# Masked self-attention of a decoder's second block: scores computed once and transposed on TensorE, against scores computed in both layouts

## The chip, the cores and the metric

The kernel runs on one core of one Trainium2 chip. The metric is the device time of one execution in microseconds, the median of several runs. A profiled execution of the same program gives the trace from which all rows below are read.

## The reference, cut to what matters

The program is a two-layer decoder over x of shape (4, 256, 128): in each layer attention, cross attention to a context of 1601 positions, and a feed-forward part. The second layer's cross attention block calls `_mha` twice, first masked from x to itself (`a1`), then from x to the context (`a2`). The part that matters is the masked call, with 16 heads of D = 32:

```python
a = jax.nn.softmax(jnp.einsum('bhsd,bhtd->bhst', q, k) * D ** (-0.5), axis=-1)
if causal:
    s, t = (a.shape[-2], a.shape[-1])
    mask = (jnp.arange(t)[None, :] > jnp.arange(s)[:, None]).astype(a.dtype)
    a = a * mask
o = jnp.einsum('bhst,bhtd->bhsd', a, v)
```

The softmax runs over all 256 keys; the mask (key t later than query s) multiplies the probabilities afterwards and nothing is normalised again. So every score enters the sums, but of the four 128x128 blocks of a head only three enter the product with v: queries 0 to 127 with keys 0 to 127 (upper triangle), queries 0 to 127 with keys 128 to 255 (whole), queries 128 to 255 with keys 128 to 255 (upper triangle).

## The kernel before, in words

The program is a sequence of stages, each with its own blocks of instructions per engine and semaphores between them; a stage begins when the one before has ended. The masked attention is `stage_narrow` (L1336), called once in `decoder` with the name `ta1`, so its tiles are `ta_...` in the trace. Its inputs are on the chip already: `a1q` and `a1k` hold the queries and keys transposed, 32 rows per head and four heads in the 128 partitions, `a1v` the values with keys in the partitions. It issues no DMA. The stage ahead of it is `stage_project_resident`; the next instructions of any weight behind it are those of `stage_output`. In between `decoder` starts the load of later weights (`stage_begin_load`).

The work is cut into 16 slices of four heads (4 batches by 4 groups). All matmul results go to eight PSUM banks, `ps[:, 0..7, 512]`. For one slice:

- `plain_scores` (L1384), for each of two pairs of heads: four float32 matmuls with 32 contraction rows and 256 columns, queries in the partitions of the result, banks 0 and 1. VectorE takes the maximum of each query over its keys (`maxima`, L1445, 128x1024).
- `split` (L1455, L1457): VectorE writes the negated maximum as two bfloat16 numbers, `ta_negm`; `shift_rows` (L1393) transposes them on TensorE into bank 7, and ScalarE copies them to `ta_shiftT` (L1500).
- `transposed_scores` (L1403, L1406): the scores a second time, with keys in the partitions, and the shift added by a small matmul; four banks, 2 to 5.
- `exponent` (L1493): one ScalarE exponential of 128x2048 into `ta_prob`.
- `masks` (L1466): two VectorE products of 128x512 with `keep_kq`, the triangle of ones.
- `weigh` (L1417, L1421, L1425): the products with v, of 128 columns, four heads abreast in four 32-column tiles, and the column sums as products with a matrix of ones, of 256 columns. All go to bank 6.
- `results` (L1506, L1507, L1509): ScalarE takes the logarithm of the sums, copies the products, and makes the inverse as an exponential; VectorE multiplies the two into the output (`divide`, L1472).

The order of each engine's work is written out by hand as a loop over the slices with offsets: TensorE handles the transposed scores of slice s + 1, plain scores of s + 3, shift rows of s + 2 and the products of s in one iteration. Each step waits for the semaphore of its input and of the buffer it overwrites. In the trace, a float32 matmul stands as two records (two passes); the transposes of other stages (L2731, L258) are float32 matmuls against an identity, 128x128.

Of the kernel before, what the change touches and what calls it, by code (L numbers as in the profile page):

```python
# [22 lines left out]
F32 = mybir.dt.float32  # L23
# [6 lines left out]
P = 128  # L30
# [1262 lines left out]

def stage_project_resident(nc, k, units, vsrc, vw, vv):
# [39 lines left out]


def stage_narrow(nc, k, name, scale, q, kk, vv, out):  # L1336


    NS, G, D = B * 4, 4, 32
    (scores, scores_read, negmax, shift_t, shift_in, st_ready, exp_done, probs_used, out_read, logged, inverted, divided,  # L1340
     masked, vec) = (k.sems[n] for n in (
         "scores", "scores_read", "negmax", "shift_t", "shift_in", "st_ready", "exp_done", "probs_used", "out_read", "act",
         "inverted", "divided", "masked", "vec"))

    with ExitStack() as ctx:
        def sb(n, shape, dtype=F32):
            return ctx.enter_context(nc.sbuf_tensor(name + "_" + n, shape, dtype))

        prob = sb("prob", [P, 2, G, 2, N])
        pm = sb("pm", [P, 2, 2, G, P])  # L1350
        onesb = sb("onesb", [P, P], BF16)
        shiftT = sb("shiftT", [P, 2, N], BF16)
        negm = sb("negm", [P, 2, 2, G, D], BF16)
        mx = sb("mx", [P, 2, G, 2])
        sums = sb("sums", [P, 2, 2 * N])
        inv = sb("inv", [P, 2, N])

        def head(g):
            return slice(D * g, D * g + D)

        with nc.Block() as block:
            @block.gpsimd
            def _(g_):
                g_.memset(negm[:, :, :, :, :], 0.0)

            @block.vector
            def _(v):
                v.memset(onesb[:, :], 1.0)

            @block.scalar  # L1370
            def _(a):
                a.preload_act_table_set(EXP_LN)

        with nc.Block() as block:
            @block.tensor
            def _(pe):
                def plain_scores(s, pair):
                    b, j = divmod(s, 4)
                    if s > 0 or pair > 0:
                        pe.wait_ge(scores_read.s, scores_read.at(2 * s + pair))  # L1380
                    for qt in range(2):
                        for h in range(2):
                            g = 2 * pair + h
                            ins = pe.matmul(k.ps[:, h, qt * N:(qt + 1) * N], q[head(g), j, b * N + qt * P:b * N + (qt + 1) * P],  # L1384
                                            kk[head(g), j, b * N:(b + 1) * N], start=True, stop=True)
                    ins.then_inc(scores.s, 1)

                def shift_rows(s):
                    pe.wait_ge(negmax.s, negmax.at(s + 1))
                    pe.wait_ge(shift_in.s, shift_in.at(s))  # L1390
                    for qt in range(2):
                        for g in range(G):
                            ins = pe.matmul(k.ps[head(g), 7, qt * P:(qt + 1) * P], negm[:, s % 2, qt, g, :],  # L1393
                                            k.identb[:, :], start=True, stop=True)
                    ins.then_inc(shift_t.s, 1)

                def transposed_scores(s):
                    b, j = divmod(s, 4)
                    pe.wait_ge(exp_done.s, exp_done.at(s))
                    pe.wait_ge(shift_in.s, shift_in.at(s + 1))  # L1400
                    for t in range(2):
                        for g in range(G):
                            pe.matmul(k.ps[:, 2 + g, t * N:(t + 1) * N], kk[head(g), j, b * N + t * P:b * N + (t + 1) * P],  # L1403
                                      q[head(g), j, b * N:(b + 1) * N], start=True, stop=False)
                        for g in range(G):
                            ins = pe.matmul(k.ps[:, 2 + g, t * N:(t + 1) * N], onesb[D * g:D * g + 2, :],  # L1406
                                            shiftT[D * g:D * g + 2, s % 2, :], start=False, stop=True)
                    ins.then_inc(st_ready.s, 1)

                def weigh(s):  # L1410
                    b, j = divmod(s, 4)
                    pe.wait_ge(masked.s, masked.at(2 * s + 2))
                    pe.wait_ge(out_read.s, out_read.at(s))
                    for t in range(2):
                        for g in range(G):
                            w = vv[:, 2 * b + t, j * P + g * D:j * P + (g + 1) * D]
                            ins = pe.matmul(k.ps[head(g), 6, t * P:(t + 1) * P], w, pm[:, s % 2, t, g, :],  # L1417
                                            start=(t == 0), stop=(t == 0), skip_group_check=True)
                    for g in range(G):
                        w = vv[:, 2 * b + 1, j * P + g * D:j * P + (g + 1) * D]  # L1420
                        ins = pe.matmul(k.ps[head(g), 6, 0:P], w, prob[:, s % 2, g, 1, 0:P], start=False, stop=True,  # L1421
                                        skip_group_check=True)
                    for t in range(2):
                        for g in range(G):
                            ins = pe.matmul(k.ps[head(g), 6, N:2 * N], k.ones[:, 0:D], prob[:, s % 2, g, t, :],  # L1425
                                            start=False, stop=(t == 1), skip_group_check=True)
                    ins.then_inc(probs_used.s, 1)

                for s in range(-3, NS):
                    if 0 <= s + 1 < NS:  # L1430
                        transposed_scores(s + 1)
                    if s + 3 < NS:
                        plain_scores(s + 3, 0)
                    if 0 <= s + 2 < NS:
                        shift_rows(s + 2)
                    if s >= 0:
                        weigh(s)
                    if s + 3 < NS:
                        plain_scores(s + 3, 1)

            @block.vector
            def _(v):
                def maxima(s, pair):
                    v.wait_ge(scores.s, scores.at(2 * s + pair + 1))
                    v.tensor_reduce(mx[:, s % 2, 2 * pair:2 * pair + 2, :],  # L1445
                                    k.ps[:, 0:2, :].rearrange("p h (q n) -> p h q n", q=2), AX.X,
                                    ALU.max).then_inc(scores_read.s, 1)

                def split(s):
                    v.wait_ge(scores_read.s, scores_read.at(2 * s + 2))  # L1450
                    if s > 1:
                        v.wait_ge(shift_t.s, shift_t.at(s - 1))
# [1829 lines left out]
```

## Time and profile before

| | |
|---|---|
| median of the runs | 2134.96 us (2133.04, 2134.96, 2138.66) |
| the profiled execution | 2131.44 us |
| span of its instructions | 2129.5 us |
| mean granted clock of TensorE | 0.854 |
| TensorE busy | 1559.2 us (73% of the span) |
| VectorE busy | 1151.1 us (54%) |
| ScalarE busy | 888.5 us (42%) |
| POOL busy | 635.2 us (30%) |

The time of an execution is a little longer than the span, which runs from the first recorded instruction to the end of the last. The busy times are sums over the whole program, whose stages differ in what bounds them; the stage in question is a small part of it. The granted clock is given as a share of full speed: 1.00 is 2.4 GHz, 0.50 is 1.2 GHz.

### The profile page before, as it was taken

The page shows a single profiled execution, that of the slowest core. Times are in us where ns is not written, and L with a number is a line of the kernel's source. Part 1 is how long each engine was busy: PE and PEld are TensorE (multiplying, and loading weights), DVE is VectorE, ACT ScalarE, POOL GpSimd, SP SyncE. Part 2 cuts the span into 40 slices and gives each one's busy share as a digit, 9 for nine tenths or more (in the row PEclk, how much of TensorE's full clock was granted, in tenths as well). Part 3 has the DMA queues.
Part 4 walks back from the last instruction along what each step waited for, and adds up shares of the span by engine and source line. Part 5 has one row for each costly group of instructions (what it writes and reads, how often), then busy time and mean ns, then how long its engine had stood idle before and what let it go on. Part 6 is the DMA issues. An engine that isn't in the chain of part 4 may idle for free. (4 is left out here: it accounts for less than half of the span.)

```text
span 2129.5 us, 41568 instructions
## 1 busy us (share of the span) xinstructions
PE 1559.2 (73%) x15933; PEld 913.5 (43%) x15933; DVE 1151.1 (54%) x2306; ACT 888.5 (42%) x1518; POOL 635.2 (30%) x520
## 2 busy tenths in 40 slices
PE   3683584499999722969899588548888888989726
PEld 1452354133333422944456255313444444444525
DVE  2573584588887135549542457335555555555144
ACT  1351362177777421311354235223545455555304
POOL 2011113000000052727444000112455445545215
PEclk8896796599999855979999779756999999999857
DMA  8523312322120070210000000031121212211202
GB/s 219 135 74 84 90 55 67 80 42 38 36 39 15 1 264 0 79 32 0 1 1 2 0 2 2 21 109 33 43 54 32 53 32 51 52 32 25 79 11 58
DMA packets 118170, 108.87 MB, mean 51 GB/s; under 512 B 21888, under 2 KB 100904, under 8 KB 117224
## 3 DMA queue, kind: packets, MB, share of 16 engines
q1 hardware_dynamic: 115560, 101.43, 18.2%
q0 software_dynamic: 2432, 4.99, 0.9%
q8 instruction: 121, 1.98, 0.4%
q14 instruction: 57, 0.47, 0.1%
HBM read 58.64 MB, written 27.99 MB: 41 GB/s over the span
## 5 line engine op out<-in xcount | busy, mean ns | idle before, releaser
L1806 DVE TENSOR_REDUCE ta_mxp<-ps 128x1 f32<-128x401 f32 x512 | 264.3, 569 | 264.7 <-PE ps L1721 261.9
L2225 DVE TENSOR_REDUCE ac_mxp<-ps 128x2 f32<-128x802 f32 x256 | 239.7, 986 | 63.0 <-PE ps L2148 61.2
L2251 ACT ACTIVATE w<-ps 128x512 f32<-128x512 f32 (+1 forms) x416 | 215.1, 604 | 89.6 <-PE ps L2164 76.7
L1829 ACT ACTIVATE ta_prob<-ps 128x2048 f32<-128x2048 f32 (+1 forms) x112 | 196.5, 1755 | 120.6 <-PE ps L1761 120.6
L2148 PE MATMUL ps<-kflat,ac_qb 48*128 48x401 bf16 x512 | 111.6, 360 | 52.4 <-DMA kflat<-kd 27.5
L1757 PE MATMUL ps<-qxf,ta_k 32*128 32x256 f32 (+1 forms) x1664 | 133.6, 405 | 12.8 <-ACT ta_shiftT L1847 9.2
L1721 PE MATMUL ps<-ta_kb,ta_qb 96*128 96x401 bf16 x512 | 130.4, 355 | 13.4 <-DMA ta_kb<-ta_kh 12.7
L1893 POOL TENSOR_TENSOR yT<-ta_prob 128x1024 f32<-128x1024 f32 x40 | 94.0, 2351 | 138.5 <-ACT ta_prob L1829 117.4
L2164 PE MATMUL ps<-ac_qb,kflat 50*128 50x256 bf16 x768 | 123.7, 280 | 12.2 <-ACT w L2251 4.9
L1893 POOL TENSOR_TENSOR z<-ta_prob 128x1024 f32<-128x1024 f32 x40 | 94.1, 2353 | 107.1 <-ACT ta_prob L1829 87.4
L2184 PE MATMUL ps<-w,vflat 128*32 128x256 f32 (+1 forms) x1664 | 121.0, 408 | 0.5 <-ACT w L2251 0.5
L1777 PE MATMUL ps<-ta_prob,ta_vs 128*32 128x256 f32 (+1 forms) x1664 | 116.8, 388 | 0.0
L2281 POOL TENSOR_TENSOR oc<-ac_sums,ac_inv 128x512 f32<-128x512 f32 x8 | 10.3, 1293 | 326.6 <-ACT ac_inv L2265 326.6
L1757 PEld LDWEIGHTS ps<-qxf,ta_k 32*128 32x128 f32 (+1 forms) x1664 | 65.8, 183 | 59.2 <-issue 36.1
L2164 PEld LDWEIGHTS ps<-ac_qb,kflat 50*128 50x128 bf16 x768 | 46.7, 96 | 96.3 <-ACT w L2251 71.4
L680 PE MATMUL ps<-a_kb,a_qb 96*128 96x128 bf16 (+1 forms) x256 | 45.8, 255 | 53.5 <-DMA a_kb<-k 51.8
L1221 DVE TENSOR_REDUCE a_mx<-ps 128x2 f32<-128x512 f32 x64 | 41.2, 686 | 74.4 <-PE ps L1162 74.4
L1721 PEld LDWEIGHTS ps<-ta_kb,ta_qb 96*128 96x128 bf16 x512 | 35.9, 99 | 104.0 <-DVE ta_mxp L1806 47.6
L829 DVE TENSOR_REDUCE a_mx<-ps 128x2 f32<-128x512 f32 (+1 forms) x96 | 64.5, 675 | 28.9 <-PE ps L683 23.7
L240 ACT ACT_TABLE_LOAD x13 | 16.7, 1283 | 143.1 <-PEq L974 76.3
L999 DVE TENSOR_TENSOR x<-ps,x 128x512 f32<-128x512 f32 x10 | 6.9, 692 | 127.1 <-PE ps L987 127.1
L2148 PEld LDWEIGHTS ps<-kflat,ac_qb 48*128 48x128 bf16 x512 | 35.4, 95 | 86.2 <-DVE ac_mxp L2225 49.4
(367 smaller groups left out, 3479.3 us busy)
## 6 DMA issues: line engine op xcount, KB each, us to landing
ta_kb<-ta_kh SPq DMA_DIRECT2D x128, 100.1 KB
ta_kb<-ta_kl SPq DMA_DIRECT2D x64, 100.1 KB
kflat<-kd SPq DMA_DIRECT2D x32, 150.1 KB
v<-p_vt SPq DMA_DIRECT2D x16, 256.0 KB, 3.2
a_vs<-v SPq DMA_DIRECT2D x32, 128.0 KB, 2.7
e_wi<-in_e_in SPq DMA_DIRECT2D x1, 4096.0 KB, 13.4
e_wd<-in_e_down SPq DMA_DIRECT2D x2, 2048.0 KB, 16.0
kd<-c_part SPq DMA_DIRECT2D x36, 100.0 KB, 2.3
```

Of the source, the lines that this page charges most:

```text
L829: v.tensor_reduce(o, i, AX.X, ALU.max).then_inc(scores_read.s, 1)
L1721: pe.matmul(bank[:, 0:401], qb[:, s % 2, g, qt * P:(qt + 1) * P], kb[:, s % 2, g, c * 400:c * 400 + 401], start=True, stop=True).then_inc( ...
L1757: pe.matmul(k.ps[0:rows, 2 + g, (t % 2) * N:(t % 2 + 1) * N], k32[r, s % 4, t * P:t * P + rows], q[r, part(s), cols], start=True, stop=False)
L1777: ins = pe.matmul(o, w, prob[0:rows, n % 3, g, (t % 2) * N:(t % 2 + 1) * N], start=(t == 0 and not ones), stop=(t == KT_CTX - 1), skip_gro ...
L1806: v.tensor_reduce(mxp[:, qt * G + g, c:c + 1], k.ps[:, turns.bank(slot), 0:401], AX.X, ALU.max).then_inc(scores_read.s, 1)
L1829: a.activation(prob[0:rows, n % 3, :, 0:w], k.ps[0:rows, 2:6, 0:w], ACT.Exp, scale=scale).then_inc(exp_done.s, 1)
L1893: g_.tensor_tensor(both[m % 2].rearrange("p (g n) -> p g n", g=G), prob[:, n % 3, :, 0:N], prob[:, n % 3, :, N:2 * N], ALU.add).then_inc(a ...
L2148: ins = pe.matmul(k.ps[:, 2 * (m % 2) + half, 0:401], qb[r, s % NB, gg, qt * P:(qt + 1) * P], kb[r, s % NB, gg, c * 400:c * 400 + 401], st ...
L2164: ins = pe.matmul(bank[:, t * N:(t + 1) * N], kb[r, s % NB, g // 2, t0:t0 + P], qb[r, s % NB, g // 2, :], start=True, stop=True)
L2184: ins = pe.matmul(k.ps[32 * g:32 * g + 32, 7, c0:c0 + N], vflat[0:rows, a0:a0 + 32], prob[0:rows, slot(s, u), cols:cols + N], start=(t == ...
L2225: v.tensor_reduce(mxp[:, :, j // 4, j % 4], k.ps[:, 2 * (m % 2):2 * (m % 2) + 2, 0:401], AX.X, ALU.max).then_inc(scores_read.s, 1)
L2251: a.activation(prob[0:rows, slot(s, u), :], k.ps[0:rows, 4 + n % 3, :], ACT.Exp, scale=scale).then_inc(exp_done.s, 1)
```

## The change

`stage_narrow` is taken out. A new `stage_turned` takes its call; it knows three kinds of mask, and here it is called with "after". It works through 32 pairs of heads instead of 16 slices of four. Per pair:

- `plain_scores`: the same four matmuls, into banks 0 and 1 or 2 and 3 in turn.
- `maxima`: the maximum as before, then `negm` as float32, one number per query and head.
- `exponent`: four ScalarE exponentials of 128x256, queries in the partitions, with the negated maximum as a bias and the row sum as a second output (`accum_out`).
- `invert` (VectorE, reciprocal of the sums), then POOL scales the probabilities in place by it, four times 128x256.
- `turn`: per head three 128x128 transposes of the scaled probabilities into one of banks 4 to 6. The three blocks are those that the mask leaves.
- `move` (VectorE): one 128x384 product per head from PSUM to `pt`, times `kept`, which holds ones for the whole block and the triangle twice.
- `weigh`: per head two products with v, of 256 and 128 columns, two 32-column tiles abreast, into bank 7; ScalarE copies bank 7 to the output once per two pairs.

There is no shift row, no column sum by matmul, no logarithm and no second set of scores. `prob` has four buffers per pair, `pt` six per head. For `mask="after"` all moves go to VectorE (`by_act` is empty).

```diff
+def blocks_of(mask):
...
+    return dict(cols=512, q=((0, 0, 2), (1, 256, 2)), turned=((0, 1, 0), (1, 1, 128), (0, 0, 256)),
+                weigh=((1, 0, 256, 0), (0, 256, 128, 0)))
...
+def stage_turned(nc, k, name, rows, D, scale, mask, q, kk, val, out, home=None):
...
+    NS = B * H // G
+    NP = NS * PG
+    RP, RT = 4, 6
...
+                    v.memset(kept[:, 0:P], 1.0)
+                    v.tensor_copy(kept[:, P:3 * P].rearrange("p (n c) -> p n c", n=2),
+                                  k.keep_kq[:, :].unsqueeze(1).broadcast_to([P, 2, P]))
...
+                def plain_scores(i):
+                    if i > 1:
+                        pe.wait_ge(exped.s, exped.at(i - 1))
...
+                    for qt, c, n in lay["q"]:
+                        for h in range(2):
+                            b, j, g, r = head(2 * i + h)
+                            qs = q[r:r + D, j, b * N + qt * P:b * N + (qt + 1) * P]
+                            bank = k.ps[:, 2 * (i % 2) + h, :]
+                            ins = pe.matmul(bank[:, c:c + n * P], qs, kk[r:r + D, j, b * N:b * N + n * P],
+                                            start=(mask != "causal"), stop=True, skip_group_check=True)
+                    ins.then_inc(scores.s, 1)
+
+                def turn(i):
+                    pe.wait_ge(scaled.s, scaled.at(i + 1))
+                    for h in range(2):
+                        u = 2 * i + h
+                        if u > 2:
+                            pe.wait_ge(*mover(u - 3))
+                        for qt, t, c in lay["turned"]:
+                            c0 = at_q[qt][0] + t * P
+                            ins = pe.transpose(k.ps[:, 4 + u % 3, c:c + P], prob[:, i % RP, h, c0:c0 + P], k.ident[:, :])
+                        ins.then_inc(turned.s, 1)
+
+                def weigh(i):
+                    s, p = divmod(i, PG)
+                    if p == 0:
+                        pe.wait_ge(stored.s, stored.at(s))
+                    for h in range(2):
+                        pe.wait_ge(*mover(2 * i + h))
+                    for n, (t, c, w, o) in enumerate(lay["weigh"]):
+                        for h in range(2):
+                            b, j, g, r = head(2 * i + h)
+                            ins = pe.matmul(k.ps[r:r + rows, 7, o:o + w], val(b, t, j, g),
+                                            pt[:, (2 * i + h) % RT, c:c + w], start=(n == 0), stop=(n == 1),
+                                            skip_group_check=True)
+                    ins.then_inc(weighed.s, 1)
+
+                for i in range(NP + 4):
+                    if i < NP:
+                        plain_scores(i)
+                    if 0 <= i - 3 < NP:
+                        turn(i - 3)
+                    if 0 <= i - 4 < NP:
+                        weigh(i - 4)
...
+                def maxima(i):
+                    v.wait_ge(scores.s, scores.at(i + 1))
+                    banks = k.ps[:, 2 * (i % 2):2 * (i % 2) + 2, :]
...
+                        ins = v.tensor_reduce(mx[:, i % 2, :, :], banks.rearrange("p h (q n) -> p h q n", q=2), AX.X,
+                                              ALU.max)
+                    ins.then_inc(maxed.s, 1)
+                    v.wait_ge(maxed.s, maxed.at(i + 1))
+                    v.tensor_scalar(negm[:, i % 2, :, :], mx[:, i % 2, :, :], -scale, None, ALU.mult).then_inc(negmax.s, 1)
+
+                def move(u):
+                    if u >= RT:
+                        v.wait_ge(weighed.s, weighed.at((u - RT) // 2 + 1))
+                    v.wait_ge(turned.s, turned.at(u + 1))
+                    bank = k.ps[:, 4 + u % 3, 0:TW]
+                    if mask == "after":
+                        v.tensor_tensor(pt[:, u % RT, :], bank, kept[:, :], ALU.mult).then_inc(moved_v.s, 1)
...
+                def invert(i):
+                    v.wait_ge(exped.s, exped.at(i + 1))
+                    if i > 1:
+                        v.wait_ge(scaled.s, scaled.at(i - 1))
+                    v.reciprocal(inv[:, i % 2, :, :], sums[:, i % 2, :, :]).then_inc(inverted.s, 1)
...
+                for i in range(NP + 5):
+                    if i < NP:
+                        maxima(i)
+                    for u in (2 * i - 6, 2 * i - 5):
+                        if u in by_vec:
+                            move(u)
+                    if 0 <= i - 1 < NP:
+                        invert(i - 1)
...
+                def exponent(i):
+                    a.wait_ge(negmax.s, negmax.at(i + 1))
+                    if i > 1:
+                        a.wait_ge(inverted.s, inverted.at(i - 1))
+                    if i >= RP:
+                        a.wait_ge(turned.s, turned.at(2 * (i - RP) + 2))
+                    for h in range(2):
+                        for qt, c, n in lay["q"]:
+                            ins = a.activation(prob[:, i % RP, h, c:c + n * P], k.ps[:, 2 * (i % 2) + h, c:c + n * P], ACT.Exp,
+                                               bias=negm[:, i % 2, h, qt:qt + 1], scale=scale,
+                                               accum_out=sums[:, i % 2, h, qt:qt + 1])
+                    ins.then_inc(exped.s, 1)
...
+                def store(s):
+                    a.wait_ge(weighed.s, weighed.at((s + 1) * PG))
+                    a.activation(out[:, s * N:(s + 1) * N], k.ps[:, 7, 0:N], ACT.Copy).then_inc(stored.s, 1)
+
+                for i in range(NP + 5):
+                    if 0 <= i - 5 < NP and (i - 5) % PG == PG - 1 and mask == "after":
+                        store((i - 5) // PG)
+                    for u in (2 * i - 6, 2 * i - 5):
+                        if u in by_act:
+                            move(u)
+                    if i < NP:
+                        exponent(i)
+
+            @block.gpsimd
+            def _(g_):
+                for i in range(NP):
+                    g_.wait_ge(inverted.s, inverted.at(i + 1))
+                    for h in range(2):
+                        for qt, c, n in lay["q"]:
+                            o = prob[:, i % RP, h, c:c + n * P]
+                            ins = g_.tensor_scalar(o, o, inv[:, i % 2, h, qt:qt + 1], None, ALU.mult)
+                    ins.then_inc(scaled.s, 1)
...
-def stage_narrow(nc, k, name, scale, q, kk, vv, out):
...
-                        stage_narrow(nc, k, "t" + unit, 32 ** -0.5, qs, ks, vv, oo)
+                        stage_turned(nc, k, "t" + unit, 32, 32, 32 ** -0.5, "after", qs, ks,
+                                     lambda b, t, j, g: vv[:, 2 * b + t, j * P + g * 32:j * P + (g + 1) * 32], oo)
```

## Rows read from the trace of the kernel before

**Rows 1.** Windows of the stage: us, busy us (instructions) per engine, granted clock, DMA.

```profile
core 0: us, PE busy (x) PEld busy (x) DVE busy (x) ACT busy (x) POOL busy (x), PEclk, DMA share, GB/s
...
1227.20:1238.40 11.20, 5.62 (x32) 3.26 (x32) 4.33 (x7) 1.67 (x2) 0.53 (x1) 0.69 0.01 1
1238.40:1254.00 15.60, 14.58 (x140) 9.99 (x140) 8.05 (x12) 4.30 (x4) 0.00 (x0) 0.50 0.00 1
1254.00:1330.50 76.50, 69.74 (x1244) 47.70 (x1240) 58.03 (x95) 45.11 (x75) 0.00 (x0) 0.99 0.01 2
```

**Rows 2.** Lines by form, 1227 to 1331 us: count | busy us, mean ns | idle before.

```profile
L1445 DVE TENSOR_REDUCE ta_mx<-ps 128x4 f32<-128x1024 f32 x32 | 39.2, 1224 | 25.7 <-PE ps L1384 25.2
L1466 DVE TENSOR_TENSOR ta_pm<-ta_prob,keep_kq 128x512 f32<-128x512 f32 x32 | 20.6, 685 | 2.8 <-ACT ta_prob L1493 2.8
L1472 DVE TENSOR_TENSOR a1o<-ta_sums,ta_inv 128x256 f32<-128x256 f32 x16 | 6.7, 417 | 2.8 <-ACT ta_inv L1509 2.8
L1507 ACT ACTIVATE ta_sums<-ps 128x256 f32<-128x256 f32 x16 | 6.1, 379 | 0.0
L1455 DVE TENSOR_SCALAR ta_negm<-ta_mx 128x8 bf16<-128x8 f32 x16 | 2.9, 184 | 0.6
```

**Rows 3.** Timeline of TensorE, 1229 to 1254 us: start, duration (us), work.

```profile
1229.17 1.13 PE L1384 MATMUL ps<-a1k,a1q 32*128 32x256 f32 x8 [2.59 <-PEq L1361]
...
1235.02 2.07 PE L1384 MATMUL ps<-a1k,a1q 32*128 32x256 f32 x8 [1.32 <-DVE ta_mx L1445]
1237.03 0.40 PE L1393 MATMUL ps<-identb,ta_negm 128*32 128x128 bf16 x8
...
1250.82 1.07 PE L1417 MATMUL ps<-ta_pm,a1v 128*32 128x128 f32 x16
...
1252.10 1.92 PE L1425 MATMUL ps<-ta_prob,ones 128*32 128x256 f32 x16
1253.96 0.80 PE L1384 MATMUL ps<-a1k,a1q 32*128 32x256 f32 x2
```

**Rows 4.** Timeline late in the stage, ScalarE and VectorE.

```profile
1314.86 1.88 ACT L1493 ACTIVATE ta_prob<-ps 128x2048 f32<-128x2048 f32 x1 [1.15 <-PE ps L1406]
...
1320.12 1.88 ACT L1493 ACTIVATE ta_prob<-ps 128x2048 f32<-128x2048 f32 x1 [1.15 <-PE ps L1406]
...
1330.01 0.43 DVE L1472 TENSOR_TENSOR a1o<-ta_sums,ta_inv 128x256 f32<-128x256 f32 x1 [2.50 <-ACT ta_inv L1509]
```

**Rows 5.** Timeline of TensorE at transposes of other stages.

```profile
854.00 3.32 PE L2731 MATMUL ps<-ident,c_both 128*128 128x128 f32 x13 [0.66 <-ACT c_rows L2789]
...
857.91 2.34 PE L2747 MATMUL ps<-e_xT,e_w 128*128 128x128 f32 x12 [0.17 <-DVE e_xT L2822]
...
1348.36 1.94 PE L258 MATMUL ps<-ident,z 128*128 128x128 f32 x8 [6.43 <-PEq L213]
```

**Rows 6.** Windows at those transposes, columns as in the first group.

```profile
850.00:854.00 4.00, 3.27 (x14) 2.48 (x14) 0.81 (x1) 2.39 (x4) 2.62 (x3) 0.50 0.07 20
854.00:858.00 4.00, 3.81 (x16) 2.88 (x16) 0.44 (x2) 2.71 (x5) 3.09 (x4) 0.50 0.27 68
858.00:860.00 2.00, 2.00 (x12) 2.00 (x13) 1.25 (x3) 1.71 (x3) 1.70 (x2) 0.63 0.41 139
1348.00:1351.00 3.00, 1.94 (x8) 1.57 (x8) 1.51 (x3) 0.00 (x0) 0.00 (x0) 0.50 0.00 0
```

**Rows 7.** Lines by form of other stages, nearest operations.

```profile
L1814 DVE TENSOR_SCALAR ta_negm<-ta_mx 128x8 bf16<-128x8 f32 x16 | 17.3, 1080 | 0.8 <-DVE ta_mx L1809 0.3
...
L2976 DVE RECIPROCAL affinity_best<-affinity_best 128x8 f32<-128x8 f32 x1 | 0.2, 203 | 0.0
...
L1031 ACT ACTIVATE fenc<-ps,col 128x256 f32<-128x256 f32 x1 | 0.5, 473 | 7.1 <-PE ps L1025 7.1
...
L1279 POOL TENSOR_TENSOR o<-xT,w 128x256 f32<-128x256 f32 x32 | 23.2, 725 | 43.9 <-ACT w L1257 43.8
...
L2961 POOL COPY keep<-x 128x1024 f32<-128x1024 f32 x2 | 2.1, 1038 | 17.2 <-ACTq L2957 9.0 <-POOLq L213 8.2
```

More of the change, by code:

```diff
@@ L1291, in stage_wide @@
         s_.passed(n_)
+def blocks_of(mask):
+    if mask is None:
+        return dict(cols=512, q=((0, 0, 2), (1, 256, 2)), turned=((0, 0, 0), (1, 0, 128), (0, 1, 256), (1, 1, 384)),
+                    weigh=((0, 0, 512 // 2, 0), (1, 256, 256, 0)))
+    if mask == "causal":
+        return dict(cols=384, q=((1, 0, 2), (0, 256, 1)), turned=((0, 0, 0), (1, 0, 128), (1, 1, 256)),
+                    weigh=((0, 0, 256, 0), (1, 256, 128, 128)))
+    return dict(cols=512, q=((0, 0, 2), (1, 256, 2)), turned=((0, 1, 0), (1, 1, 128), (0, 0, 256)),
+                weigh=((1, 0, 256, 0), (0, 256, 128, 0)))
```

233 lines of the change are left out of this document (70 added, 163 removed).

## Prediction

> **What bounds the kernel now.** I read the windows first, because the change touches one stage of a long kernel: the masked attention of the second block, `stage_narrow` in instance `ta1`. It occupies 1227.2 to 1330.5 us, 103.3 of the span's 2129.5 us [rows 1], so nothing the change does there can give back more than 5%. The reader is to see two things in these windows. TensorE is busy for 69.74 of the 76.5 us after 1254, while VectorE has 58.03 and ScalarE 45.11: TensorE sets the pace, VectorE is not far behind. And the granted clock is 0.50 (1.2 GHz) from 1238.4 to 1254 although TensorE is busy 14.58 of those 15.60 us, then 0.99 (2.4 GHz) to the end.
>
> The second view is the lines of the stage [rows 2], for the price of each VectorE and ScalarE operation. The third is the timeline, once at the low clock [rows 3] and once near the end of the stage [rows 4]. Two exponentials of successive slices start at 1314.86 and 1320.12: a slice of four heads takes 5.26 us at the full clock, so two heads take 2.63 us. That is the number to beat: the new loop handles two heads per iteration, 32 times. The last instruction of the stage ends at 1330.01 + 0.43 = 1330.44 us.
>
> **What the change removes.** Per slice, the second set of scores, the shift rows with their copy, the column sums by a matrix of ones, logarithm, inverse exponential and division go. What comes, per pair of heads: scores once (four matmuls of 256 columns, two row tiles side by side, as now), six 128x128 float32 transposes, products with v (per head 256 and 128 columns, two 32-column tiles side by side instead of four), on VectorE the maximum, its negation, two masked evictions of 128x384 and a reciprocal of 128x4, on ScalarE four exponentials of 128x256 with a bias and a row sum, on POOL four scalings of 128x256. No DMA is issued inside the stage in either version and none is moved, so SP's queue and POOL's DMA queue are as before. The preparation (a table load in both) gains a memset and a copy on VectorE, at most 0.69 us each [rows 2], hidden behind the table load; if they were not, 1 us.
>
> **TensorE's price at the low clock.** A float32 matmul stands in the trace as two passes. Scores: the eight passes of one pair start at 1235.02 and the next kind of work at 1237.03, so 2.01 us [rows 3]. Transposes: eight take 1.94 us [rows 5], also at 0.50 [rows 6], so 0.24 each and 1.46 for six. Products: sixteen passes of 256 columns, four tiles abreast, go from 1252.10 to 1253.96, 1.86 us for four rounds [rows 3]; the new form needs two rounds of 256 and two of 128 columns, three quarters of that, 1.40 us. Sum 4.87. Each figure holds one change from one kind of work to the next, and the new loop has three per pair. `turn` waits for `scaled` and for two evictions, `weigh` for two evictions; I add 0.1 for these waits and take 5.0 us. From below: if the tails (about 0.2 us of each of the three) disappeared under what follows, 4.3. From above: with the full 2.07, 1.94 and 1.92 of the rows less nothing for hiding, corrected for six of eight transposes and three of four rounds, and half a microsecond of waiting, 5.3.
>
> **The others at any clock.** VectorE per pair: 1.224 (maximum, the same shape as L1445) + 0.184 + two evictions, each between 0.417 (256 columns) and 0.685 (512), by their middle 0.55, + 0.203 (the reciprocal of 128x8) = 2.71 us [rows 2, 7]. ScalarE: 4 x 0.473 (128x256 from PSUM with a bias) = 1.89; no row shows what a row sum adds, so between nothing and one more small instruction each, at most the 0.379 of L1507: 1.89 to 3.41, plus 0.19 for the output copy, which moves here from VectorE's division. I take 2.5, as a sum rides along with a pass. POOL: 256 columns cost between a quarter of the copy's 1.038 and the 0.725 of a two-input product, so 1.0 to 2.9 per pair; one tensor input makes it nearer the copy: 1.6. All lie under 5.0, so at the low clock they cost nothing: TensorE hides them. If the clock were high that cover is gone, and VectorE's 2.71 is what counts.
>
> **Which clock?** This decides the sign. What the rows show of the clock: it fell during the first scores of the stage, which leave TensorE waiting (0.69 over 1227.2 to 1238.4); through 1238.4 to 1254 it stayed at 1.2 GHz while TensorE ran 32-row scores nearly without a break; it was at 2.4 GHz after 1254, right behind 3 us of 128-row products with four tiles abreast (from 1250.82) [rows 1, 3]. Thirteen transposes from 854.00, nearly end to end and after as many before, saw 0.50 throughout; the rise came in the next window, with 128x128 matmuls [rows 5, 6]. The new loop is made of what did not raise it: 32-row scores on two row tiles, transposes, and products with half as many tiles abreast. Its beginning is as thin as the old one: scores of pairs 0 and 1, then a wait for the first exponentials before any transpose. So it should fall as before, at the same place, and then not rise: 1.2 GHz for the whole stage.
>
> The Trainium skill, page "TensorE: Matmul & The Clock Gate", section "Part 4: PE-mode transpose", says that the full clock does not engage for transposes, which do not count as work the way matmuls do. The trace agrees as far as it goes (0.50 over both windows of transposes). By that rule the sum is the one below; if transposes counted as matmuls do, it would be nearer the first rival's.
>
> **The sum.** The first scores start at 1229.17, as now [rows 3]. Scores have two buffers, so pair i+2 waits for the exponentials of pair i: 1.13 + 1.22 + 0.18 + about 2.1 + 0.3 for handing over = 4.9 us, then with scores at the low clock 5.8: iteration 4, the first with all three parts, starts near 1240. Then 28 iterations of 5.0 = 140. Then three iterations without scores (2.9 each), the last product (1.4) and its copy (0.6): 10.7. End near 1390.7 against 1330.44: 60 us later. What is late next is `stage_output`, which simply starts later; it waits for this stage alone. The profiled execution took 2131.44 us (2 beyond its span), so 2191.5; the median of the runs shown, 2134.96, is 3.5 above that execution, so I forecast **2195 us**. With 4.3 to 5.3 per pair and 3 us either way at the ends: 2172 to 2208.
>
> **Rivals.**
> *The clock stays high (or comes back early).* Mechanism: transposes and products together keep it at 2.4 GHz. Then TensorE needs 1.13 + 0.73 + 0.70 = 2.56 per pair and VectorE's 2.71 binds, with waits say 3.0. For it: six of the transposes use the whole array, and the rows show no mix of them with scores. Against: rows 3 and 6 as above. Time: 1229.2 + 9.8 + 28 x 3.0 + 7 = 1330, no change: 2134, and 2127 at 2.75 per pair. It decides from the point where TensorE's iteration is under 2.63 us and so is VectorE's. The same skill page, section "Why this matters for your kernels", says that a TensorE kept busy without long gaps gets its full clock; by that the time is this rival's. The trace of this stage differs: 14.58 busy of 15.60 us, at 0.50.
>
> *High clock, but VectorE waits for POOL.* POOL is idle in this stage now [rows 1]; the change puts it to work beside VectorE. A VectorE tensor_scalar of 128x8 took 0.184 us here and 1.080 in the later cross attention [rows 2, 7]. Once per pair that makes 2.71 + 0.90 = 3.61, and 28 x 3.6 ends at 1347: 2151. At the low clock it is hidden.
>
> *The clock alternates.* Half the iterations at each: 28 x 3.95 + 20 ends at 1360: 2164.
>
> **How the numbers follow.** Low clock throughout 0.80, alternating 0.08, high clock 0.08, high clock with waits for POOL 0.04. The likeliest is 2195 and its own range 2172 to 2208, which holds it 9 times in 10 (0.72). To hold 8 in 10 over all cases I reach a little to both sides, to 2162 (half of the alternating case, 0.04) and 2212 (0.03). About 0.3%, 6.4 us, is what a measurement here can tell from no change. Faster by more: only the high clock at 2.75 or better, 0.03. Within: the rest of that case, 0.05. Slower: 0.92.
>
> **What the changed profile would show.** Right: granted clock 0.50 from about 1231 to the end of the stage; a period near 5.0 us per pair with TensorE busy nearly all of it; VectorE waiting for scores or transposes, 2.7 us busy per pair; the stage some 160 us long. Wrong in size: 2.01, 1.46 or 1.40 off in their rows. Wrong in kind: clock 1.00 in the middle of the stage, a period under 3.2 us, or ScalarE or POOL above 5 us per pair with TensorE waiting for `scaled`.

## The result, and the profile after

The changed kernel takes 2163.07 us in the median of four runs (2158.24 to 2170.47), the kernel before beside it 2136.18 us: a ratio of 1.013, with a 95% interval of 1.009 to 1.0169. It is slower, by 27 us and not by the 60 that were forecast. The profiled execution, one of the two faster of the four, took 2158.27 us with a span of 2156.3; the mean granted clock is 0.855, against 0.854 before. That last pair of numbers already speaks against the forecast: a stage of 160 us at half clock would have pulled the mean down.

The windows of the stage in the changed kernel (columns as in [rows 1]): the first scores, the loop before the clock rises, the loop after it, the emptying.

```profile
1231.80:1236.40 4.60, 1.16 (x16) 0.79 (x16) 2.69 (x4) 1.92 (x9) 0.00 (x0) 0.76 0.01 2
1236.40:1247.90 11.50, 11.30 (x48) 7.23 (x50) 6.46 (x14) 7.51 (x33) 11.17 (x13) 0.50 0.01 1
1247.90:1344.70 96.80, 72.75 (x592) 45.34 (x588) 68.14 (x135) 55.94 (x230) 96.80 (x109) 1.00 0.00 1
1344.70:1355.30 10.60, 5.79 (x50) 3.51 (x50) 3.15 (x7) 0.77 (x2) 7.18 (x8) 1.00 0.01 2
```

Two columns matter. The granted clock is 0.50 for 11.5 us and then 1.00 for the rest. And the engine that is never idle is POOL: 96.80 of 96.80 us, with TensorE at 72.75 and VectorE at 68.14. In [rows 1] the same place had TensorE at 69.74 of 76.5 and POOL at nothing.

The groups of instructions of the stage, by line and shape (count, busy us, mean ns, idle time before them and what ended it):

```profile
L1503 POOL TENSOR_SCALAR ta_prob<-ta_prob,ta_inv 128x256 f32<-128x256 f32 x128 | 115.1, 923 | 40.3 <-DVE ta_inv L1445 40.3
L1472 ACT ACTIVATE ta_prob<-ps,ta_negm 128x256 f32<-128x256 f32 x128 | 58.8, 472 | 47.1 <-DVE ta_negm L1429 46.9
L1425 DVE TENSOR_REDUCE ta_mx<-ps 128x4 f32<-128x1024 f32 x32 | 39.2, 1225 | 32.3 <-PE ps L1379 32.3
L1437 DVE TENSOR_TENSOR ta_pt<-ps,ta_kept 128x384 f32<-128x384 f32 x64 | 32.7, 552 | 8.4 <-PE ps L1391 7.6
L1391 PE MATMUL ps<-ident,ta_prob 128*128 128x128 f32 x192 | 29.3, 291 | 27.6 <-POOL ta_prob L1503 27.4
L1472 ACT ACTIVATION_READ_ACCUMULATOR ta_prob<-ps,ta_negm 128x1 f32 x128 | 26.1, 204 | 0.0
L1429 DVE TENSOR_SCALAR ta_negm<-ta_mx 128x4 f32<-128x4 f32 x32 | 9.1, 286 | 1.1
L1485 ACT ACTIVATE a1o<-ps 128x256 f32<-128x256 f32 x16 | 6.3, 392 | 10.3 <-PE ps L1403 10.3
L1445 DVE RECIPROCAL ta_inv<-ta_sums 128x4 f32<-128x4 f32 x32 | 5.4, 168 | 0.7 <-ACT ta_prob L1472 0.7
```

POOL's scalings take 0.923 us each and follow each other every 0.90 (115.1 us for 128 of them), so 3.60 us per pair of heads. They idle once, before the first; after that the transposes wait for POOL, 27.4 us in all. The waits of a stretch in the middle (1260 to 1340 us; total, times, longest) put it the same way. ScalarE's wait is the longest, but it is for VectorE, which waits for TensorE's scores, and those stand in line behind the transposes that wait for POOL:

```profile
ACT ta_prob L1472 <- DVE ta_negm L1429: 33.4, 22, 1.9
PEld ps L1391 <- POOL ta_prob L1503: 28.3, 22, 1.3
DVE ta_mx L1425 <- PE ps L1379: 21.9, 22, 1.0
PE ps L1391 <- POOL ta_prob L1503: 19.5, 22, 0.9
```

The timeline shows one whole iteration at the low clock, then the steady state, then the emptying (start, duration, work, idle time before):

```profile
1242.04 2.08 PE L1379 MATMUL ps<-a1k,a1q 32*128 32x256 f32 x8
...
1244.04 1.54 PE L1391 MATMUL ps<-ident,ta_prob 128*128 128x128 f32 x6
...
1245.51 1.50 PE L1403 MATMUL ps<-ta_pt,a1v 128*32 128x256 f32 x8
...
1246.94 1.57 PE L1379 MATMUL ps<-a1k,a1q 32*128 32x256 f32 x8
...
1323.16 0.88 PE L1391 MATMUL ps<-ident,ta_prob 128*128 128x128 f32 x6 [0.89 <-POOL ta_prob L1503]
...
1326.76 0.87 PE L1391 MATMUL ps<-ident,ta_prob 128*128 128x128 f32 x6 [0.89 <-POOL ta_prob L1503]
...
1344.74 0.88 PE L1391 MATMUL ps<-ident,ta_prob 128*128 128x128 f32 x6 [1.95 <-POOL ta_prob L1503]
...
1348.33 0.64 PEld L1391 LDWEIGHTS ps<-ident,ta_prob 128*128 128x128 f32 x6 [2.21 <-POOL ta_prob L1503]
...
1354.64 0.38 ACT L1485 ACTIVATE a1o<-ps 128x256 f32<-128x256 f32 x1 [4.22 <-PE ps L1403]
```

At the low clock an iteration took 1246.94 - 1242.04 = 4.90 us. In the middle it is 1326.76 - 1323.16 = 3.60, and in the emptying 1348.33 - 1344.74 = 3.59, though VectorE and ScalarE have almost nothing left to do there: POOL's price is its own, not one that VectorE beside it makes. The last instruction of the stage ends at 1355.02 us and the first scores start at 1231.85, so the stage takes 123.2 us against 101.3 (1229.17 to 1330.44 in [rows 3, 4]): 21.9 of the 26.8 us by which the two spans differ. The stage starts 2.7 us later in this execution than in that of before, behind code that is the same in both.

### The profile page after: what moved, and what is told of

It reads as the page before. It is cut to its first block and busy times, and to the rows that moved or that the text cites. A ratio compares the mean times of both kernels' runs of the same rounds, so it can differ in the third digit from the quotient of the medians.

```text
span 2156.3 us, 40574 instructions
## 1 busy us (share of the span) xinstructions
PE 1565.6 (73%) x15229; PEld 911.6 (42%) x15229; DVE 1162.7 (54%) x2355; ACT 904.8 (42%) x1710; POOL 749.6 (35%) x647
## 5 line engine op out<-in xcount | busy, mean ns | idle before, releaser
L1503 POOL TENSOR_SCALAR ta_prob<-ta_prob,ta_inv 128x256 f32<-128x256 f32 x128 | 115.1, 923 | 40.3 <-DVE ta_inv L1445 40.3
L945 POOL TENSOR_TENSOR o<-a_sums 128x256 f32 (+1 forms) x32 | 23.2, 724 | 161.9 <-DVE a_sums L854 161.9
L1472 ACT ACTIVATE ta_prob<-ps,ta_negm 128x256 f32<-128x256 f32 x128 | 58.8, 472 | 47.1 <-DVE ta_negm L1429 46.9
```

What stands on the lines that cost most here:

```text
L1503: ins = g_.tensor_scalar(o, o, inv[:, i % 2, h, qt:qt + 1], None, ALU.mult)
```

## The experiments

Two questions stand: what sets the 3.6 us per pair, and what raised the clock. For the first, theory 1 is POOL's scalings and theory 2 the round of waits over the two score buffers, with POOL's records only stretched by it. For the second, theory A is that transposes count as work, theory B that the products of 128 rows raise the clock.

**Fewer columns on POOL.** Of the queries 128 to 255 only the keys 128 to 255 enter the products, so the other half needs no scaling:

```diff
-                            o = prob[:, i % RP, h, c:c + n * P]
+                            o = prob[:, i % RP, h, c + qt * P:c + n * P]
```

> POOL scales only what the products use: for queries 128 to 255 the 128 columns of keys 128 to 255, instead of 256. Theory 1 (POOL's four scalings, 0.90 us each in the changed kernel, set the pace of 3.60 us per pair): POOL falls to 2 x 0.90 + 2 x 0.45 = 2.7 us if its price goes by columns; then TensorE (about 2.7 at the full clock) and VectorE (2.6) are as slow, period about 2.8, 28 x 0.8 = 22 us less than the changed kernel: near 2141 us. If POOL's price is per instruction, nothing changes. Theory 2 (the round of waits over two score buffers sets 3.6 and POOL's records are only stretched): period stays 3.6, time 2163 us.

Measured: 2147.68 us, ratio to before 1.005 (1.0032 to 1.0067). POOL's two groups and the transposes ten pairs apart:

```profile
L1503 POOL TENSOR_SCALAR ta_prob<-ta_prob,ta_inv 128x256 f32<-128x256 f32 x64 | 59.3, 927 | 44.5 <-DVE ta_inv L1445 44.5
...
L1503 POOL TENSOR_SCALAR ta_prob<-ta_prob,ta_inv 128x128 f32<-128x128 f32 x64 | 38.8, 606 | 0.0
```
```profile
1273.41 0.88 PE L1391 MATMUL ps<-ident,ta_prob 128*128 128x128 f32 x6 [0.18 <-POOL ta_prob L1503]
...
1302.99 0.88 PE L1391 MATMUL ps<-ident,ta_prob 128*128 128x128 f32 x6 [0.25 <-POOL ta_prob L1503]
```

The period falls to 29.58 / 10 = 2.96 us, so theory 2 is out. It falls less than by columns, because half the columns cost 0.606 and not 0.46: POOL's price is part per column, part per instruction. POOL is still the last.

**Another form on POOL.** The scaling as a product of two tensors, the inverse repeated along the row:

```diff
-                            ins = g_.tensor_scalar(o, o, inv[:, i % 2, h, qt:qt + 1], None, ALU.mult)
+                            ins = g_.tensor_tensor(o, o, inv[:, i % 2, h, qt:qt + 1].broadcast_to([P, n * P]), ALU.mult)
```

> POOL's scaling is written as a product of two tensors, the inverse being repeated along the row; same columns, same four instructions. Theory 1 with the price of a two-input product in the trace of before (0.725 us for 128x256): 2.9 us per pair, period 2.9 to 3.0, some 18 us less than the changed kernel: near 2145 us, and POOL still the last. Theory 2: period 3.6, 2163 us. If a POOL operation on 256 columns costs 0.90 in either form: 2163 us too, with POOL's mean at 0.90.

Measured: 2142.85 us, ratio 1.0024 (1.0006 to 1.0041), with all 256 columns scaled. POOL's group, and two products ten pairs apart:

```profile
L1503 POOL TENSOR_TENSOR ta_prob<-ta_prob,ta_inv 128x256 f32<-128x256 f32 x128 | 74.5, 615 | 61.1 <-DVE ta_inv L1445 61.1
```
```profile
1273.95 0.84 PE L1403 MATMUL ps<-ta_pt,a1v 128*32 128x256 f32 x8 [0.38 <-ACT a1o L1485]
...
1302.63 0.84 PE L1403 MATMUL ps<-ta_pt,a1v 128*32 128x256 f32 x8 [0.38 <-ACT a1o L1485]
```

The two-tensor form costs 0.615 us where the one with a scalar per partition costs 0.923. POOL now waits for the reciprocal (42.1 of the 61.1 us idle lie before its first scaling, the other 19.0 in the loop), the period is 28.68 / 10 = 2.87, and in every second pair TensorE waits 0.38 us for ScalarE's copy of the output. The expected time was met, but the last engine is another than expected. Some 20 of the 27 us that the change costs go with POOL's instruction form alone.

**What raised the clock.** Three kernels first, each of which leaves out work of TensorE: products of 16 columns instead of 256 and 128; no transposes; no transposes with the faster POOL form, so that TensorE waits less. Where the transposes are left out, the evictions read PSUM banks that were set to zero, so that `pt`, which streams through TensorE in the products, holds nothing but zeros.

```diff
-                            ins = pe.matmul(k.ps[r:r + rows, 7, o:o + w], val(b, t, j, g),
-                                            pt[:, (2 * i + h) % RT, c:c + w], start=(n == 0), stop=(n == 1),
+                            ins = pe.matmul(k.ps[r:r + rows, 7, o:o + 16], val(b, t, j, g),
+                                            pt[:, (2 * i + h) % RT, c:c + 16], start=(n == 0), stop=(n == 1),
```

> Leaves out most of the products with v (16 columns of each instead of 256 and 128; the output is not the reference's); scores and transposes stay. Asks what raised the clock near 1247 us. Theory A (transposes count as work): the granted clock comes to 1.00 within some 15 us of the stage's start, pace still POOL's 3.6 us, time 2160 us. Theory B (the 128-row products raise it, as in the kernel before): 0.50 to the end of the stage, 2.08 + 1.54 + about 0.4 = 4.0 us per pair, time 2172 us.

```diff
+                    v.memset(k.ps[:, 4:7, :], 0.0)
...
-                            ins = pe.transpose(k.ps[:, 4 + u % 3, c:c + P], prob[:, i % RP, h, c0:c0 + P], k.ident[:, :])
-                        ins.then_inc(turned.s, 1)
+                        pe.sem_inc(turned.s, 1)
```

> Leaves out the transposes (the evictions read a PSUM that was set to zero; the output is not the reference's); scores and products stay. Theory A (transposes raised the clock): 0.50 through the stage, TensorE 2.08 + 1.5 = 3.6 us per pair, level with POOL's 3.6, so the time stays near 2163 us and the granted clock tells. Theory B (products raise it): 1.00 within some 15 us of the start, TensorE busy 1.9 us of each 3.6.

> Leaves out the transposes (evictions read a PSUM set to zero; the output is not the reference's) and takes the two-tensor scaling on POOL, so that TensorE doesn't wait for POOL. If the transposes' share of the work is what raised the clock, 0.50 throughout, 2.08 + 1.5 = 3.5 us per pair, TensorE busy nearly all the time. If the clock stayed low without transposes only because TensorE had gaps, 1.00 from some 10 us after the start, 2.7 us per pair (VectorE).

Measured, one run each: 2176.97, 2159.66 and 2161.06 us. The window of 1240 to 1300 us in each, in that order, for the second and third with the one of 1300 to 1340 us, as the first still holds the beginning of their loop:

```profile
1240.00:1300.00 60.00, 59.87 (x336) 41.01 (x335) 38.84 (x79) 32.69 (x135) 58.23 (x66) 0.50 0.00 1
```
```profile
1240.00:1300.00 60.00, 53.42 (x248) 26.86 (x244) 40.52 (x81) 32.86 (x136) 58.11 (x65) 0.50 0.00 1
1300.00:1340.00 40.00, 37.75 (x177) 18.99 (x176) 25.87 (x54) 22.53 (x93) 39.25 (x45) 0.50 0.00 1
```
```profile
1240.00:1300.00 60.00, 52.84 (x246) 26.73 (x242) 39.65 (x81) 34.40 (x142) 37.23 (x64) 0.50 0.00 1
1300.00:1340.00 40.00, 37.97 (x178) 19.05 (x176) 26.86 (x57) 22.99 (x95) 25.60 (x44) 0.50 0.00 1
```

All three stay at 0.50, to the end of the loop. The first speaks against A as it stands: scores and transposes with hardly any products don't raise the clock, although TensorE is busy 59.87 of 60 us. Its loop differs from the changed kernel's in the columns of the products alone, so products of 16 columns are not enough. The other two seem to speak against B, as their scores and products don't raise the clock either; but their products are of zeros, and no kernel here left out the transposes and kept the real values. The changed kernel has the same scores, products and transposes together, and there the clock rose after 11.5 us of the loop. Three readings are left: the transposes add to what counts; or they only close gaps, since without them TensorE idles a little (37.97 of 40 us busy in the third, where it waits for the output copy); or whole products of real values are enough, and those of zeros count for less. Two more kernels bear on this, both with the faster POOL form. The first puts six score matmuls of 128 columns where the transposes were, so that its products are not of zeros; the second leaves the transposes out, again with products of zeros, and has no gaps, its output copy being moved as in the next group.

```diff
-                            ins = pe.transpose(k.ps[:, 4 + u % 3, c:c + P], prob[:, i % RP, h, c0:c0 + P], k.ident[:, :])
+                            ins = pe.matmul(k.ps[:, 4 + u % 3, c:c + P], q[r:r + D, j, b * N + qt * P:b * N + (qt + 1) * P],
+                                            kk[r:r + D, j, b * N + t * P:b * N + (t + 1) * P], start=True, stop=True,
+                                            skip_group_check=True)
```

> Puts six more score matmuls (32 rows, 128 columns) in the place of the six transposes of a pair, on top of the two-tensor scaling on POOL (the output is not the reference's). It asks whether the transposes count towards the rise of the clock, or only close the gaps between scores and products. If they count: 0.50 throughout with TensorE busy nearly all the time, about 2.08 + 1.5 + 1.5 = 5 us per pair, some 65 us more than with transposes: about 2210 us. If closed gaps were enough: 1.00 from some 15 us after the start, 2.9 us per pair, about 2143 us.

```diff
                     for h in range(2):
+                        if h == 1 and i > 4 and i % 2 == 1:
+                            store((i - 5) // 2)
...
-                            ins = pe.transpose(k.ps[:, 4 + u % 3, c:c + P], prob[:, i % RP, h, c0:c0 + P], k.ident[:, :])
-                        ins.then_inc(turned.s, 1)
+                        pe.sem_inc(turned.s, 1)
```

> Leaves out the transposes again (evictions read a PSUM set to zero; the output is not the reference's), with the two-tensor scaling on POOL and the output copied between the two heads' exponentials, so that nothing holds TensorE between scores and products. If the kernels without transposes stayed low because of TensorE's gaps, the clock now comes to 1.00 within some 15 us of the loop: about 2135 us. If the amount of work is what counts and scores with products are too little of it, 0.50 throughout with TensorE busy nearly all the time, 2.01 + 1.43 = 3.44 us per pair: about 2155 us.

Measured, one run each: 2145.32 and 2153.85 us. The windows of the first ahead of the rise and behind it, and of the second in the middle of its loop with two of its iterations:

```profile
1237.00:1252.00 15.00, 10.82 (x79) 8.13 (x74) 9.25 (x18) 9.44 (x40) 7.74 (x14) 0.50 0.00 1
1254.00:1330.00 76.00, 64.59 (x734) 49.34 (x730) 63.30 (x134) 54.73 (x225) 60.39 (x104) 1.00 0.01 2
```
```profile
1270.00:1310.00 40.00, 40.00 (x188) 20.20 (x188) 32.37 (x60) 24.79 (x102) 26.69 (x46) 0.50 0.00 1
...
1281.82 1.50 PE L1401 MATMUL ps<-ta_pt,a1v 128*32 128x256 f32 x8
1283.25 2.08 PE L1380 MATMUL ps<-a1k,a1q 32*128 32x256 f32 x8
1285.26 1.50 PE L1401 MATMUL ps<-ta_pt,a1v 128*32 128x256 f32 x8
```

The second shows that closed gaps are not enough. Without transposes TensorE is busy 40.00 of 40 us, its products come every 1285.26 - 1281.82 = 3.44 us, more often than in the changed kernel's iteration of 4.90, and the clock stays at 0.50 to the end. The first shows that it need not be transposes: score matmuls in their place, which run partly beside the others, raise it as well. Its expectation had taken that outcome for a sign that closed gaps are enough; the second corrects this.

Which of the other two readings holds stays open, because the second kernel differs from the first not only in the six matmuls between scores and products but also in the zeros. The traces fit both. In the changed kernel the clock rose right behind the first products (from 1245.51 us), and in the first of these two as well (products from 1249.27, 0.50 up to 1252). The kernel before reached 0.99 with scores and products of real values, four tiles abreast, and none of these transposes [rows 1, 3].

**What comes after POOL.** Three kernels built on the two-tensor form. The first copies the output between the exponentials of the two heads:

```diff
                     for h in range(2):
+                        if h == 1 and i > 4 and i % 2 == 1:
+                            store((i - 5) // 2)
```

> On top of the two-tensor scaling on POOL: ScalarE copies the output between the exponentials of the two heads instead of ahead of the next pair, so that the products of the next slice don't wait for it (0.38 us of TensorE's time in every second pair). If TensorE is the last behind POOL, the period falls from 2.87 to 2.64 us and the time by 28 x 0.22 = 6 us against the kernel with that scaling alone, to about 2137 us, level with before. If VectorE (1.23 + 0.2 to 0.45 + 1.01 + 0.16 = 2.6 to 2.85) is, it falls by less than 3 us.

Measured: 2136.4 us, ratio 0.999 (0.9974 to 1.0007).

The second makes the products once per slice, four heads abreast:

```diff
-                    if 0 <= i - 4 < NP:
-                        weigh(i - 4)
+                    if 0 <= i - 4 < NP and i % 2 == 1:
+                        weigh((i - 4) // 2)
...
+                        for u in range(4 * s, 4 * s + 4):
+                            b, j, g, r = head(u)
```

> On top of the two-tensor scaling on POOL: the products are made once per slice, for four heads in four column tiles, instead of once per pair in two (eight buffers for the evicted blocks instead of six). TensorE falls from 2.64 to about 2.3 us per pair and no longer waits for the output copy. VectorE is then the last with 2.6 to 2.7: about 2138 us. If VectorE's time hides behind TensorE's instead, period 2.4 and 2131 us. If the clock stays at 0.50, TensorE needs 2.08 + 1.54 + about 0.8 = 4.4: 2185 us.

Measured: 2136.81 us, ratio 0.9992 (0.9977 to 1.0007).

The third adds to the second that the queries come scaled from the projection and that the reduction gives the maximum negated:

```diff
-                    v.tensor_scalar(negm[:, i % 2, :, :], mx[:, i % 2, :, :], -scale, None, ALU.mult).then_inc(negmax.s, 1)
+                        v.tensor_reduce(negm[:, i % 2, :, :], banks.rearrange("p h (q n) -> p h q n", q=2), AX.X,
+                                        ALU.max, negate=True).then_inc(negmax.s, 1)
```

> On top of the four heads abreast: queries are scaled when they are projected, and the maximum comes negated from the reduction, so VectorE loses the small product between the two (0.17 to 0.45 us per pair) and ScalarE gets its bias so much earlier. If VectorE is the last there, period 2.4 to 2.45, 28 x 0.2 = 5 to 6 us less than with four abreast alone: about 2132 us, 4 us below the kernel before. If POOL (4 x 0.583 = 2.33) with its wait for the reciprocal or TensorE is, it gains nothing.

Measured: 2126.06 us, ratio 0.9928 (0.9909 to 0.9948): this version beats both kernels. The window of 1270 to 1310 us in the three, and VectorE's small product in the first:

```profile
1270.00:1310.00 40.00, 39.71 (x330) 25.19 (x328) 38.80 (x75) 30.72 (x127) 34.55 (x60) 1.00 0.01 2
...
L1429 DVE TENSOR_SCALAR ta_negm<-ta_mx 128x4 f32<-128x4 f32 x15 | 6.2, 411 | 0.5
```
```profile
1270.00:1310.00 40.00, 36.81 (x335) 23.68 (x332) 37.20 (x77) 31.77 (x131) 35.91 (x62) 1.00 0.01 2
```
```profile
1270.00:1310.00 40.00, 37.91 (x373) 24.88 (x370) 35.84 (x67) 33.86 (x140) 37.73 (x66) 1.00 0.01 2
```

A pair has 22 matmul records (8 + 6 + 8), so their number in 40 us gives the period of the first: 40 x 22 / 330 = 2.67 us. The other two make their products in one block per two pairs, so there the scores four pairs apart give it, and VectorE's small product in the second stands behind them:

```profile
1285.38 1.13 PE L1379 MATMUL ps<-a1k,a1q 32*128 32x256 f32 x8
...
1295.82 1.13 PE L1379 MATMUL ps<-a1k,a1q 32*128 32x256 f32 x8
...
L1427 DVE TENSOR_SCALAR ta_negm<-ta_mx 128x4 f32<-128x4 f32 x15 | 4.3, 286 | 0.5
```
```profile
1285.28 1.13 PE L1379 MATMUL ps<-a1k,a1q 32*128 32x256 f32 x8
...
1295.05 1.13 PE L1379 MATMUL ps<-a1k,a1q 32*128 32x256 f32 x8
```

That is 10.44 / 4 = 2.61 and 9.77 / 4 = 2.44 us. In the first, TensorE (39.71 of 40) and VectorE (38.80) are both full, so taking work from TensorE alone, as the second does, brings almost nothing: the period hardly moves and TensorE falls to 36.81. Taking VectorE's small product away, which cost 0.286 us a time in the second, brings 0.17 us per pair, 4.8 us over 28 pairs; the medians of the second and third differ by 10.8. The part above 4.8 isn't explained by the stage: in the profiled executions it takes 96.3 us in the second and 94.3 in the third, where the clock rose later.

## Why the prediction was right or wrong

The direction was right by luck, the size wrong by more than half, and the mechanism of the sum wrong. The forecast had the change slower because of a low clock; the clock was high, and the change came out slower because of POOL's price, which the forecast took to be hidden under TensorE.

*The clock.* This is the step that failed: "So it should fall as before, at the same place, and then not rise: 1.2 GHz for the whole stage." It did fall at the same place, at the first scores (0.76 over 1231.8 to 1236.4). It rose 11.5 us into the loop and stayed. The argument took each ingredient of the new loop by itself, found a row in which that ingredient had not raised the clock, and concluded for the mix. The kernels above confirm that scores and transposes with hardly any products don't do it; with products of 256 and 128 columns in the mix the clock rose. Whether the transposes are needed beside them, or only some work that leaves real values for the products, no run here tells apart. 28 iterations at 3.60 instead of the forecast 5.0 are 39 us less, about the distance between the 60 us forecast for the stage and the 21.9 measured. The Trainium skill, page "TensorE: Matmul & The Clock Gate", section "Part 4: PE-mode transpose", says that the full clock doesn't engage for transposes, as they don't count as busy the way matmuls do. The kernel with thin products agrees (0.50 with TensorE busy 59.87 of 60 us). The prediction went further than that: it took transposes, scores and products together to stay low as well, and the measured clock was 1.00.

*TensorE's price at the low clock.* Right: from start to start 2.00, 1.47 and 1.43 in the one whole iteration at 0.50, 4.90 in all, where 2.01, 1.46 and 1.40 with 0.1 for waits gave 5.0. Its bound from above was added up wrongly (its terms give 5.5, not 5.3), which changes nothing here.

*VectorE's and ScalarE's prices.* VectorE's were right in sum, 2.70 us per pair against 2.71: maximum 1.225, eviction 0.552 (0.55 forecast), reciprocal 0.168 (0.203), small product 0.286 (0.184). ScalarE's 2.5 was on the high side: exponentials and copies are busy (58.8 + 6.3) / 32 = 2.03 per pair. An exponential with its row sum holds ScalarE no longer than the 0.47 taken for it without: 58.8 us are busy for 128 of them, the read of the sum (0.2) lying beside the next.

*POOL's price.* This term was mis-sized, and its bound was wrong: 1.6 us per pair within 1.0 to 2.9, against 3.60 measured. It is the second step that failed: "one tensor input makes it nearer the copy" was the wrong choice between two rows: the form with a scalar per partition costs more than the two-input product, not less. The Trainium skill, page "GPSIMD Engine Reference", section "4.1 Engine selection", ranks the two forms as the prediction did, one-input work near line rate and two-input work about twice as slow as on VectorE. On this chip and with this operation the one-tensor form took 0.923 us and the two-tensor form 0.615. At the low clock either price, 3.60 or 1.6, would have been hidden under TensorE's 4.90, as the prediction says; at the high clock it set the pace.

*The rivals.* The high clock with VectorE held up by POOL gave 3.61 us per pair and 2151 us; the period was 3.60, but that is a coincidence. VectorE's small product rose only from 0.184 to 0.286 us where the rival needed 1.08, and the emptying of the loop shows POOL at the same pace with VectorE nearly idle. The plain high-clock rival had its clock right and lacked POOL; with POOL's form exchanged and the output copy moved it is what the chip does: 2.67 us per pair, 2136.4 us, no change.

*The range.* It reached down to 2162 for the sake of an alternating clock, and that is where the time lies, for a cause that the prediction didn't hold: luck again.

What stays open: when in the stage the clock rises. In the changed kernel it came after 11.5 us of the loop; in the kernel with the negated maximum, whose loop began at 1239.18 us, the window of 1257 to 1262 was still at 0.60 in the mean, some 20 us on, and the rise came with its second block of products (from 1259.91), not behind its first (from 1251.51). What in the mix raises the clock stays open as well.

## What to carry to other kernels

Price an engine that is idle now as carefully as the one that binds: here the added work on an idle POOL became the new bound, and the nearest rows, a copy and a two-input product, lay almost a factor of three apart per column. When the clock decides the sign, don't reason from rows that show the parts of a mix one at a time; keep both clocks as full cases and work out the other engines' periods for each, since what is hidden under one is the bound under the other. A kernel that leaves out a step also changes the values that later steps work on; where the question is what the hardware responds to, keep those values real. And when the first bound is gone, look which engines stand just behind it: with TensorE and VectorE both full, taking work from TensorE alone brought nothing (2136.4 and 2136.81 us), and taking some from VectorE as well brought a gain (2126.06, of which the stage explains 4.8 us).

## What the runs showed of the hardware

- On POOL, 128x256 float32 in place: 0.923 us with a scalar per partition, 0.615 as a product of two tensors with the second repeated along the row; 128x128 with the scalar 0.606.
- Scores of 32 rows with transposes and products of 16 columns left the granted clock at 0.50 for as long as the loop ran, with TensorE busy 59.87 of 60 us; so did scores with products of zeros, busy 40.00 of 40. Scores, transposes and whole products together raised it, and so did further score matmuls in the transposes' place. In the changed kernel it then stayed at 1.00 with TensorE busy only 72.75 of 96.80 us, and through the emptying with 5.79 of 10.60.
- VectorE's product of 128x4 took 0.17 us in the first pairs, 0.286 in the mean of the changed kernel and 0.411 with the two-tensor form and the moved copy. POOL's work beside it is not enough to slow it: at 1239.85 us, with POOL busy, it took 0.17 as well, and at 1249.83 it took 0.47. What makes the difference was not tried.
